# Attention of layer 0: PSUM banks dealt out as three and four instead of four and three

**Profile.** How to read it: one execution, slowest core, us unless ns; L and a number is a source line. 1 busy time by engine, 2 the same in 40 slices (tenths; PEclk the granted TensorE clock), 3 DMA queues, 4 the chain that set the end, 5 groups by cost and what they waited for, 6 DMA issues and landing times. The chain is left out here.

```text
span 1489.8 us, 21698 instructions
## 1 busy us (share of the span) xinstructions
PE 1392.0 (93%) x7200; PEld 1018.4 (68%) x7200; DVE 1087.9 (73%) x2551; ACT 944.0 (63%) x1637; POOL 428.4 (29%) x538
## 2 busy tenths in 40 slices
PE   6899998799999999999989999899997899989997
PEld 4677886555656555555558887677775688877776
DVE  6665687888877877878327668877787577867765
ACT  5675884356777777767768888755553455455554
POOL 6200001542252351431100001954553100024554
PEclk9899999799999999999999999999998899999999
DMA  5410110000000000000023111122321100022232
GB/s 157 146 43 33 40 58 1 1 0 2 1 1 1 1 1 1 1 1 1 1 86 144 43 44 43 62 88 108 114 103 48 42 15 15 8 87 100 100 114 85
DMA packets 24239, 72.28 MB, mean 49 GB/s; under 512 B 2624, under 2 KB 13120, under 8 KB 19584
## 3 DMA queue, kind: packets, MB, share of 16 engines
q1 hardware_dynamic: 23408, 70.86, 13.9%
q10 hardware_dynamic: 720, 0.04, 0.0%
HBM read 67.35 MB, written 3.54 MB: 48 GB/s over the span
## 5 line engine op out<-in xcount | busy, mean ns | idle before, releaser
L1460 DVE TENSOR_REDUCE mx<-ps 128x1 f32<-128x384 f32 (+2 forms) x384 | 218.2, 601 | 49.2 <-PE ps L1327 48.3
L1327 PE MATMUL ps<-kT_m,qT_m 128*128 128x512 f32 (+3 forms) x640 | 240.5, 407 | 11.4 <-DVE mx L1457 4.0
L818 ACT ACTIVATE h<-ps,b1T 128x512 f32<-128x512 f32 x256 | 166.9, 682 | 81.8 <-PE ps L506 62.7
L1434 ACT ACTIVATE prob<-ps 128x512 f32<-128x512 f32 (+1 forms) x320 | 161.3, 592 | 75.7 <-PE ps L1347 74.7
L829 DVE TENSOR_TENSOR h_lo<-h,h_hi 128x1024 fp32r<-128x1024 f32 x128 | 162.6, 1272 | 59.6 <-ACT h_hi L823 59.6
L1327 PEld LDWEIGHTS ps<-kT_m,qT_m 128*128 128x128 f32 x640 | 120.7, 193 | 97.2 <-DVE mx L1460 40.7
L1457 DVE CUSTOM_DVE_ANT_0 ps<-ps,maskw 128x512 f32<-128x512 f32 (+3 forms) x256 | 155.9, 624 | 32.6 <-PE ps L1327 32.2
L1434 ACT ACTIVATE probx<-ps 128x512 f32<-128x512 f32 (+2 forms) x320 | 138.5, 502 | 53.9 <-PE ps L1347 51.5
L1013 DVE TENSOR_TENSOR hs_lo<-hs,hs_hi 128x512 fp32r<-128x512 f32 x136 | 110.7, 814 | 73.5 <-ACT hs_hi L982 71.7
L982 ACT ACTIVATE hs_hi<-hs 128x512 fp32r<-128x512 f32 x136 | 86.0, 632 | 121.8 <-DVE hs L1040 121.8
L935 POOL TENSOR_TENSOR sgw<-sg,cwb1a 128x512 f32<-128x512 f32 x64 | 84.9, 1328 | 233.1 <-ACT sg L999 222.1
(11 more groups left out here) (237 smaller groups left out, 3060.9 us busy)
## 6 DMA issues: line engine op xcount, KB each, us to landing
cwb<-cwd SPq DMA_DIRECT2D x32, 512.0 KB, 3.7
cwb1a<-cwd SPq DMA_DIRECT2D x16, 1024.0 KB, 4.7
cwb1b<-cwd SPq DMA_DIRECT2D x16, 1024.0 KB, 4.6
wraw<-in_W SPq DMA_DIRECT2D x16, 256.0 KB, 3.4
m1raw<-in_m SPq DMA_DIRECT2D x1, 3264.0 KB, 13.1
w0d<-W SPq DMA_DIRECT2D x1, 2048.0 KB, 9.8
W<-w0d SPq DMA_DIRECT2D x1, 2048.0 KB, 9.6
tabq<-in_rope SPq DMA_DIRECT2D x8, 256.0 KB, 3.0
```

The costliest lines, as they stand in the source:

```text
L818: nc.scalar.activation(h[:, c, :], ps[:, c, :], ACT.Gelu, bias=b1T[:, e * CH + c:e * CH + c + 1]).then_inc(h_done, 1)
L1327: nc.tensor.matmul(o, qT_m[:, g % 2, hd, t * P:(t + 1) * P], kT_m[:, k0:k1], start=True, stop=True).then_inc(mx_ps, 1)
L1434: nc.scalar.activation(slots(quad, u, hd, hd + 1)[:, 0, jd * P:], ps[:, a0_s_bank(quad, i), jd * P:], ACT.Exp, scale=SCALE0).then_inc(exp0 ...
L1460: nc.vector.tensor_reduce(out=mx0[:, g % 2, t, hd, c:c + 1], in_=ps[:, bank, 0:w], axis=AX.X, op=ALU.max).then_inc(mx_done, 1)
```

**Timings so far.**

| view | value |
|---|---|
| profiled execution: time; span | 1491.53 us; 1489.8 us |
| max-side matmuls (L1327) | 640, first start 263.4 us, last 706.3 us |
| score-side matmuls (L1347) | 640, first start 282.4 us, last 759.9 us |
| 460 to 500 us: PE, weight loads, DVE, ACT busy | 39.09, 24.45, 31.19, 30.11 us of 40 |
| 740 to 780 us: PE, weight loads, DVE, ACT busy | 35.90, 22.04, 8.72, 27.52 us of 40 |
| granted TensorE clock, 340 to 740 us; 740 to 780 us | 1.00; 0.91 |

**Reference program.**

```python
scores = jnp.einsum('bhqd,bhkd->bhqk', q, k) * scale
scores = jnp.where(causal[None, None], scores, -jnp.inf)
att = jax.nn.softmax(scores, axis=-1)
y = jnp.einsum('bhqk,bhkd->bhqd', att, v)
...
return y @ Wc
```

**Modification.** The transposes and the max items share banks 0 to 2 in turn, the score items banks 3 to 6, in all quads to the end. The handing over of two banks in the last quad is gone. A score item waits for the exponential four items back, where it was three back (five back late in the last quad).

```diff
-            placed, held, turn, narrow = [], {}, 0, False
+            placed, held, turn = [], {}, 0
             for step in steps:
                 if step[2] in ("TQ", "TK", "MX", "TB", "TO", "YT", "WC", "P1", "P2", "P4"):
-                    bank = 2 + turn % 2 if narrow else turn % 4
+                    bank = turn % 3
                     placed.append((step, bank, held.get(bank)))
                     held[bank] = step
                     turn += 1
-                elif step[1:6] == (QUADS - 1, "S", GROUPS - 1, 0, 2):
-                    placed.append((step, None, (held[0], held[1])))
-                    narrow = True
...
-        S_BANKS = (4, 5, 6, 0, 1)
-        LAST_S = 96
-
-        def a0_s_bank(quad, i):
-
-            return 4 + i % 3 if quad < QUADS - 1 or i < LAST_S else S_BANKS[(i - LAST_S) % 5]
+        def a0_s_bank(i):
+
+            return 3 + i % 4
...
-                apart = 4 if quad == QUADS - 1 and i >= LAST_S + 3 else 2
-                pe.wait_ge(exp0_done, SS * quad + (i - apart if i > 2 else 0) + CREDIT)
-                nc.tensor.matmul(ps[:, a0_s_bank(quad, i), jd * P:], keys, queries[:, jd * P:], start=True, stop=True).then_inc(s0_ps, 1)
+                pe.wait_ge(exp0_done, SS * quad + (i - 3 if i > 3 else 0) + CREDIT)
+                nc.tensor.matmul(ps[:, a0_s_bank(i), jd * P:], keys, queries[:, jd * P:], start=True, stop=True).then_inc(s0_ps, 1)
```

More of the change, by code:

```diff
@@ L1249, in a0_walk @@
                 if first <= at < last:
-                    act_on(eng, quad, kind, args, bank, before_it and (before_it if kind == "S" else (before_it[1], *before_it[2:])))
+                    act_on(eng, quad, kind, args, bank, before_it and (before_it[1], *before_it[2:]))
         MX_CREDIT = 1000
@@ L1299, in a0_pe_values @@
             last.then_inc(pv_ps, 1)
-        S_BANKS = (4, 5, 6, 0, 1)
-        LAST_S = 96
-        def a0_s_bank(quad, i):
-            return 4 + i % 3 if quad < QUADS - 1 or i < LAST_S else S_BANKS[(i - LAST_S) % 5]
+        def a0_s_bank(i):
+            return 3 + i % 4
         def a0_pe_step(pe, quad, kind, args, bank, before_it):
[L1309 to L1313, removed]
+            a0_wait_bank(pe, before_it)
             if kind in ("TQ", "TK"):
@@ L1433, in a0_act_step @@
                 act.wait_ge(s0_ps, SS * quad + i + 1)
-                nc.scalar.activation(slots(quad, u, hd, hd + 1)[:, 0, jd * P:], ps[:, a0_s_bank(quad, i), jd * P:], ACT.Exp, scale=SCALE0).then_inc(exp0_done, 1)
+                nc.scalar.activation(slots(quad, u, hd, hd + 1)[:, 0, jd * P:], ps[:, a0_s_bank(i), jd * P:], ACT.Exp, scale=SCALE0).then_inc(exp0_done, 1)
                 if kt == 1 and g and hd == 3:
```

**Outcome.** The kernel now needs 1.8% more time.

The changed kernel took 1521.37 us (1520.62 to 1522.78, four runs) against 1496.84 us before: a ratio of 1.018, 95% interval 1.0151 to 1.0209, 24.5 us slower. The profiled execution after took 1521.74 us, its span is 1520.0 us. The two profiled executions lie further apart in span, 1520.0 - 1489.8 = 30.2 us, as the one before was about 5 us under its median.

What follows compares the result with a forecast made beforehand. The prediction took TensorE's one ordered list in layer 0's attention, held up by matmuls waiting for banks, as the bound. Its terms, 12 - 5 + 2 = plus 9 us on 1495.7 us, gave 1504 us, range 1492 to 1520 us.

Steps and rivals of the forecast that it cites:

- The max ring has the larger stalls: Layer 0's attention, 300 to 700 us: max items waited 58.7 us for VectorE's maxima, score items 11.6 us for ScalarE's exponentials.
- The waits for maxima grow by about 40% of 58.7 us: Weight loads of max items, with three banks for four: waits for VectorE's maxima grow by some 24 us.
- half of it lengthens TensorE's path: Max items: half of the 24 us of added waiting counts on TensorE's ordered list, plus 12 us.
- The fourth score bank takes 5 us off: Score items: a fourth bank removes most of 11.6 us of waits for exponentials, half of which counts, minus 5 us.
- Four score banks in place of five at the end of the last quad cost 2 us: End of the last quad: the score ring drops from five banks to four, where waits were 12.1 us; plus 2 us.
- VectorE has one bank less to work on while TensorE does value matmuls: Max side during value matmuls: VectorE has one bank less to work on; given beside the plus 12 us, without its own size.

**Why the prediction was right on the side and wrong on the size.**

The main cause of the 24.5 us is the ring of max items (the matmuls whose scores VectorE reduces to row maxima) cut from four PSUM banks to three. With three score banks in both, three max banks took 1529.66 us and four 1499.88 us: 29.8 us for that one bank. It costs because the round trip of a bank no longer fits: in a burst behind value matmuls the bank of a masked item was loaded again after 1.48 us, when with four banks the third load behind such a one came after 1.09 us and the fourth after 1.50 us. Of the loss on max items with no transpose near, 8.3 of 10.8 us fall on those whose bank last held a masked item. With every reduction cut to 128 columns the gap between the two ways of dealing fell from 24.5 to 6.6 us. How much of the round trip's cost is the bank's own latency and how much VectorE's queue (0.2 us of the 1.48) stays open.

- *The max ring has the larger stalls, so taking its bank costs more than the scores gain.* Right: 1521.4 us against 1496.8 us, and the waits of max items for maxima between 300 and 700 us rose from 58.7 to 71.7 us. On what a repeating gap means the Trainium skill, page "Perfetto Trace Analysis", section "Optimization Strategy", says that the same gap recurring on the engine that should be saturated can mean too little SBUF or PSUM for the next tile. The trace agrees: waits of 0.16 and 0.36 us ahead of the fourth and fifth max item behind a run of value matmuls with three banks, none shown there with four.
- *The waits for maxima grow by about 40% of 58.7 us, 24 us, and half of it lengthens TensorE's path: plus 12 us.* This is the step that failed: the term came out at 27.7 us, from the first max matmul to the last one. The share of about a half was near, the growth was not. All waits ahead of the weight loads of max items went from 97.2 to 142.6 us over the kernel, 45 us more, and 0.6 of that lengthened the path. Those named after maxima grew by only a quarter, from 70.6 to 88.2 us. The forecast scaled up these alone and put the others at nothing: waits named issue rose from 5.6 to 27.5 us, though some of them only changed name, and waits for the copies of transposes, which hold one of the same banks, from 6.7 to 17.7 us. And a share taken of an old total says little of a threshold: where a round trip of 1.48 us lies between the 1.09 us of three items and the 1.50 us of four, a bank fewer turns many waits of nothing into short ones.
- *The fourth score bank takes 5 us off by removing the waits for exponentials.* The waits went, from 11.6 to 1.5 us between 300 and 700 us, but not the time: from the first max matmul to the last one it is 470.8 us with three score banks and 470.6 us with four. Counted matmul by matmul, the score matmuls gained 4.6 us there and the max items lost 4.1 us. The whole kernel was 8.3 us faster for the fourth score bank (1529.7 against 1521.4 us), near the 5 us by luck: of it, 3.8 us are at the end, from the last max to the last score matmul (59.0 against 55.2 us), and in the two traces 4.1 us lie ahead of the first max matmul, where no score item has run yet.
- *Four score banks in place of five at the end of the last quad cost 2 us.* Right in size: from the last max to the last score matmul 53.6 us before, 55.2 us after. With three score banks and no hand-over it was 59 us, and the kernel took 1499.9 us against 1493.7 us.
- *VectorE has one bank less to work on while TensorE does value matmuls.* A part. With runs of half the length the changed kernel took 1511.3 us and the kernel before 1493.1 us: 10 us back of the changed one's time, 18 us of gap left.

A rival theory fell too: that VectorE's total pace makes the loss. With the off-diagonal reductions halved both kernels were faster, the changed one by 23 us, and still 23 us apart. Its pace has a part at most: in the traces the loss between the first and the last max matmul was then 20.2 us, for 27.7. The diagonal ones, whole, kept their length, and the loss on max items with no transpose near then fell wholly on those behind a diagonal one (11.2 us; the others gained 2.2 us).

Open remains how much the transposes cost by themselves. Counted matmul by matmul in the traces they and the max items behind them carry some 12 of the 28 us, and as much when the reductions are short. With all of them in one bank of their own, apart from three banks of max items, the kernel took 1538.8 us; there they waited for each other, and the end of the last quad grew from 59 to 67 us. The max items, with no transpose among them, still lost 11.8 us against four banks.

**What to carry to other kernels.**

Size a PSUM ring by its round trip: load, matmul, the consumer's start, its length and its release, set against the time in which the producer comes back to the same bank. Here three banks lost at the items with the longest trips, and four mostly covered them; more than four were not tried. Count what else takes a turn in the ring: a transpose that waits for another engine's copy takes one bank out of three for that time. And price a buffer taken away by that comparison, not by a percentage of the stalls seen with it.

**What the runs showed of the hardware that was not expected.**

A reduction starts late even on an idle VectorE: behind one run of value matmuls after the change a max matmul started at 457.23 us and its reduction at 457.71 us, 0.48 us later. With each max matmul paired with its reduction, the median over those for which VectorE stood waiting is 0.51 us before (72 cases) and 0.52 us after (91 cases), nearly as long as the reduction of 384 columns itself (0.55 us). TensorE in the meantime goes on: before the change two max matmuls with one score matmul between them start 0.46 us apart in the median, while the profile calls a max matmul 0.41 us long in the mean and a score matmul 0.39 us in the median. That fits the Trainium skill, page "TensorE: Matmul & The Clock Gate", section "Step-by-step: what each phase is for", by which the drain of one matmul overlaps the fill of the next. So a TensorE that was busy for 432.9 of 443.1 us before and 455.6 of 470.8 us after shows 5 us more idle time where 28 us were lost.
